# Graph-network edge stage: node-number row moved to PSUM, three product banks, a lower class limit, 38 early chunks

**Profile.** The page is one execution under the profiler, slowest core; times in us unless marked ns, Lnnn a source line. Parts: engine busy times, 40 slices in busy tenths (PEclk is TensorE's granted clock), DMA queues, the critical chain, the costliest instruction groups (busy, mean ns, idle before and its releaser), DMA issues. The chain is left out here.

```text
span 7343.1 us, 82225 instructions
## 1 busy us (share of the span) xinstructions
PE 4151.9 (57%) x24153; PEld 3361.2 (46%) x24154; DVE 3318.8 (45%) x7869; ACT 2319.5 (32%) x3091; POOL 2678.4 (36%) x2667
## 2 busy tenths in 40 slices
PE   4322731021111118989999698988931795565556
PEld 2111520010000006777777586868931794555554
DVE  5222630320000007988788766456820574444444
ACT  0000010000000005655555455557820673333333
POOL 4555057657777770000000000000067105555552
PEclk7665865555555559999999898988965897777777
DMA  9400000010000008947658287852433433333331
GB/s 360 165 0 0 0 2 0 0 35 12 16 18 16 18 18 311 369 162 267 236 179 289 93 288 218 290 178 87 149 118 101 129 119 104 106 104 107 107 99 54
DMA packets 356834, 903.64 MB, mean 123 GB/s; under 512 B 113103, under 2 KB 137793, under 8 KB 354380
## 3 DMA queue, kind: packets, MB, share of 16 engines
q1 hardware_dynamic: 212108, 640.65, 26.0%
q10 hardware_dynamic: 58353, 179.61, 6.5%
q0 software_dynamic: 86096, 79.98, 4.7%
HBM read 694.16 MB, written 205.84 MB: 123 GB/s over the span
## 5 line engine op out<-in xcount | busy, mean ns | idle before, releaser
L1665 POOL DMA_INDIRECT adj_t<-cell_val,cell_at x832 | 825.3, 992 | 461.7 <-issue 368.0
L701 DVE TENSOR_SCALAR_CACHE_REDUCE big<-ps 128x512 f16<-128x512 f16 (+2 forms) x724 | 430.1, 652 | 1246.4 <-remote 1199.2
L1725 POOL DMA_INDIRECT edges_halves<-local,gather_idx x832 | 881.1, 1059 | 263.3 <-issue 263.3
L1128 POOL DMA_INDIRECT big<-table,gather_idx x656 | 663.6, 1012 | 843.9 <-DVE stage L1257 334.9
L863 PE MATMUL ps<-tiles_r,stage_r 128*128 128x512 f32 x2028 | 809.7, 399 | 35.0 <-ACT tiles_r L796 27.9
L1730 POOL DMA_INDIRECT big<-edges_halves,pair_idx x8 | 7.7, 959 | 1776.9 <-DVEq L371 1774.8
L870 PE MATMUL ps<-stage,big 128*128 128x130 f32 x4046 | 500.7, 281 | 248.0 <-issue 232.4
L2043 PE MATMUL ps<-big,ident_h 128*128 128x104 bf16 (+1 forms) x2880 | 360.2, 256 | 455.9 <-issue 455.0
L870 PEld LDWEIGHTS ps<-stage,big 128*128 128x128 f32 x4046 | 484.2, 197 | 258.6 <-issue 254.7
L1128 POOL DMA_INDIRECT x_fm<-table,gather_idx x272 | 260.6, 958 | 921.1 <-DMA table<-cell_at 817.1
L2430 DVE TENSOR_TENSOR big<-ps,stage 128x1248 bf16<-128x1248 f32 x192 | 270.4, 1452 | 515.8 <-remote 367.9
(11 more groups left out here) (463 smaller groups left out, 8584.2 us busy)
## 6 DMA issues: line engine op xcount, KB each, us to landing
onehot<-adj_t SPq DMA_DIRECT2D x332, 512.0 KB
big<-adj_t SPq DMA_DIRECT2D x332, 512.0 KB
onehot<-adj_s SPq DMA_DIRECT2D x170, 512.0 KB
adj_t<-rows ACTq DMA_DIRECT2D x13, 6656.0 KB
adj_s<-big ACTq DMA_DIRECT2D x157, 512.0 KB
stage<-local_rows SPq DMA_DIRECT2D x116, 512.0 KB
big<-adj_s SPq DMA_DIRECT2D x84, 512.0 KB
x_fm<-adj_s SPq DMA_DIRECT2D x84, 512.0 KB
```

The lines of the kernel that those rows point to most:

```text
L701: last = nc.vector.tensor_scalar(turned[turn % RING][:, j, of, :].rearrange("p m c -> p (m c)"), flips[turn % 2][:, j, of, :].rearrange("p ...
L1128: return nc.gpsimd.indirect_dma_start(out, None, table[0:N, :], bass.IndirectOffsetOnAxis(gather_idx[:, t:t + 1], 0))
L1665: nc.gpsimd.indirect_dma_start(out, bass.IndirectOffsetOnAxis(cells[:, c:c + 1], 0), cell_val[:, c:c + 1], None).then_inc(S(name), 16)
L1725: nc.gpsimd.indirect_dma_start(edges_halves, bass.IndirectOffsetOnAxis(slot_at[:, at:at + 1], 0), slot_val[:, at:at + 1], None).then_inc(h ...
```

**Starting point.**

| | before |
|---|---|
| median of three runs | 7340.41 us |
| the profiled execution's own time | 7344.89 us |
| its span in the profile | 7343.1 us |
| mean granted TensorE clock | 0.745 of full speed |
| PE, DVE, ACT, POOL busy, whole span | 57%, 45%, 32%, 36% |
| last product of the attention pass (L870) starts | 6036.7 us |
| first and last one-hot of the edge stage (L1242) start | 6110.5 and 7249.9 us |
| 6200 to 6400 us: PE, DVE, ACT, POOL busy | 117.65, 95.42, 70.29, 110.35 us |

**Reference program.**

```python
# third layer, L2: attention over edges, then
x = _layernorm(x + _L2_gnn_ref(x, ..., edge_index))
# fourth layer, L3
src, dst = edge_index
e_in = concatenate([x[src], x[dst]], axis=-1)
edge_new = relu(e_in @ We1 + be1) @ We2 + be2
agg = segment_sum(edge_new, dst, num_segments=N)
x = _layernorm(x + x + _mlp(concatenate([x, agg]), Wn1, bn1, Wn2, bn2))
```

**Patch.** It does four things. `RANKS` goes from 5 to 4, so that `LATE_FROM` goes from 2048 to 1536 nodes. `EARLY` goes from 34 to 38 chunks, so that the loop has 19 turns in place of 17, and 2 direct chunks are left over in place of 14. In the attention pass the steps behind a finished group come at other turns, and the last ones (`x3_kept`, `p_products`, `p_kept`) now run one group behind the pass and no longer two. In the edge stage the node numbers 0 to 127 are copied once into PSUM bank 7, where the comparison that makes the one-hot tile reads them, and the target products rotate through banks 4, 5 and 6 in place of 4 to 7, with a wait for the half-chunk three before in place of four before.

```diff
-RANKS = 5
+RANKS = 4
-EARLY = 34
+EARLY = 38
+        iota_bank = ps[:, 7, 0:P]
...
-                    if t == 9 and MODES[p] == "att" and behind_two(n, i):
+                    if t == 3 and MODES[p] == "att" and behind_two(n, i):
                         p_stored(n - 2 + LOOPED * i, two_back(n, g, i))
...
-                    if t == 0 and behind_two(n, i):
-                        x3_kept(n - 2 + LOOPED * i, two_back(n, g, i))
-                    if t == 5 and behind_two(n, i):
-                        p_kept(n - 2 + LOOPED * i)
+                    if t == 10 and n > 0:
+                        x3_kept(n - 1 + LOOPED * i, GROUPS - 1 if isinstance(i, int) and n == 1 else g - 1)
+                    if t == 12 and n > 0:
+                        p_kept(n - 1 + LOOPED * i)
...
-                    if mode == "att" and n > 0 and t == 10:
+                    if mode == "att" and n > 0 and t == 6:
                         x3_flips(n - 1 + LOOPED * i)
-                    if mode == "att" and t == 1 and behind_two(n, i):
-                        p_products(n - 2 + LOOPED * i)
+                    if mode == "att" and n > 0 and t == 9:
+                        p_products(n - 1 + LOOPED * i)
...
+                self.at = x - 1 if x else h
...
+            def q_bank(self, g):
+                return ps[:, 4 + (2 * self.at + g) % 3, :]
...
-                    wait(pe, S("edge_pre"), 2 * (spot.u - 2) + g + 1)
+                    wait(pe, S("edge_pre"), 2 * spot.u + g - 3 + 1)
...
-                    iota[:, :].unsqueeze(1).to_broadcast([P, CH, P]),
+                    iota_bank.unsqueeze(1).to_broadcast([P, CH, P]),
...
+            chain(dve)(nc.vector.tensor_copy(iota_bank, iota[:, :]))
             hots(Spot(0, 0))
```

More of the change, by code:

```diff
@@ L756, in weighed @@
                                              scale=stage_nm[:, KT * t + m, P + 1:P + 2]).then_inc(S("weight_act"), 1)
-                    if t == 0 and behind_two(n, i):
-                        x3_kept(n - 2 + LOOPED * i, two_back(n, g, i))
-                    if t == 5 and behind_two(n, i):
-                        p_kept(n - 2 + LOOPED * i)
+                    if t == 10 and n > 0:
+                        x3_kept(n - 1 + LOOPED * i, GROUPS - 1 if isinstance(i, int) and n == 1 else g - 1)
+                    if t == 12 and n > 0:
+                        p_kept(n - 1 + LOOPED * i)
                     if t == 3 and n > 0:
                         att_relu(n - 1 + LOOPED * i, GROUPS - 1 if isinstance(i, int) and n == 1 else g - 1)
-                    if t == 8 and n > 0:
+                    if t == 6 and n > 0:
                         att_deviation(n - 1 + LOOPED * i, GROUPS - 1 if isinstance(i, int) and n == 1 else g - 1)
@@ L804, in matrix_act @@
             if MODES[p] == "att":
-                x3_kept(GROUPS - 2, GROUPS - 3)
                 att_relu(GROUPS - 1, GROUPS - 2)
                 att_deviation(GROUPS - 1, GROUPS - 2)
-                p_kept(GROUPS - 2)
                 x3_kept(GROUPS - 1, GROUPS - 2)
@@ L892, in matrix_pe @@
             if mode == "att":
-                p_products(GROUPS - 2)
                 x3_flips(GROUPS - 1)
@@ L1049, in body @@
                             att_inverse(n - 1 + LOOPED * i, before)
-                    if t == 6 and n > 0 and mode == "att":
+                    if t == 4 and n > 0 and mode == "att":
                         att_added(n - 1 + LOOPED * i, before)
-                    if t == 10 and n > 0 and mode == "att":
+                    if t == 7 and n > 0 and mode == "att":
                         att_normed(n - 1 + LOOPED * i, before)
@@ L1226, in body @@
                 for g in range(2):
-                    wait(pe, S("edge_pre"), 2 * (spot.u - 2) + g + 1)
+                    wait(pe, S("edge_pre"), 2 * spot.u + g - 3 + 1)
                     for u in range(4 * g, 4 * g + 4):
-                        last = nc.tensor.matmul(ps[:, 4 + 2 * h + g, (u % 4) * P:(u % 4 + 1) * P], ring_ohT[:, h * CH + u, :],
+                        last = nc.tensor.matmul(spot.q_bank(g)[:, (u % 4) * P:(u % 4 + 1) * P], ring_ohT[:, h * CH + u, :],
                                                 q_nm[:, bass.ds(blk[u] * P, P)], start=True, stop=True,
@@ L1257, in gathered @@
                     nc.vector.tensor_tensor(
-                        ring_e[:, h * CH + 4 * g:h * CH + 4 * g + 4, :].rearrange("p t e -> p (t e)"), ps[:, 4 + 2 * h + g, :],
+                        ring_e[:, h * CH + 4 * g:h * CH + 4 * g + 4, :].rearrange("p t e -> p (t e)"), spot.q_bank(g),
                         spot.rows()[:, 4 * g:4 * g + 4, :].rearrange("p t f -> p (t f)"), ALU.add).then_inc(S("edge_pre"), 1)
```

**Outcome.** The edit cost 0.71% of the run time.

The changed kernel takes 7392.02 us (median of 8 runs, 7385.94 to 7397.96), the kernel before 7339.04 us (8 runs, 7334.31 to 7346.81): a ratio of 1.0071, 95% interval 1.006 to 1.0082, so 53 us slower. The profiled execution took 7396.81 us, its span 7394.9 us, at a mean granted clock of 0.748 (before 0.745).

The account below looks back on a forecast made before the run. It took the hand-over, then the edge stage's loop of VectorE and TensorE, to bound the kernel, with slack in the gathers. 75 - 2 - 13 - 5 = +55 us gave 7395 us, range 7325 to 7430.

Parts of the forecast that it names:

- The hand-over: Between attention pass and edge stage: waiting for late early chunks starts the edge stage near 6180 us, 75 us later.
- four pairs of early chunks: Before the edge stage: 64 gathers wait for the whole table, at about 6050 us, and take some 88 us.
- the forecast's 8 us: Before the edge stage: estimated landing and storing after the four late pairs' gathers, to about 6147 us.
- the last 15 pieces of `x_fm`: Before the edge stage: filling stops at the 11th piece; the 15 left then take some 33 us.
- All 272 early gathers fit into the attention pass: Attention pass, kernel before: the gathers take 374 us, 1.37 us each, and end 300 us ahead of it.
- the sum had 2 us for that: End of the attention pass: storing table rows sooner gives perhaps 2 us, as the early gathers weren't late.
- Twelve closing chunks: Edge stage: gather-bound closing chunks at 10.9 us become loop chunks at 9.8, 13 us back.
- The comparison: Edge stage: reading PSUM, it should stay near 1.2 us.
- Gathers less disturbed by it: Edge stage: gathers less disturbed by the comparison give perhaps 5 us.
- The third bank's stricter wait: Edge stage: the wait falls where TensorE idles; no time was put on it.
- The rival: Edge stage: half the adds' idle goes, some 108 us, time about 7287 us; chance of over 0.2% faster 0.2.

**Why the prediction was right on the time and wrong in its terms.**

The forecast was 7395 us, 55 us slower; 53 us was measured. The main cause of the outcome is that an early gather is not hidden anywhere: four more early chunks, 32 gathers, lengthen the stretch from the first finished group of the attention pass to the edge stage by 43 us, 1.34 us each. The old kernel with 38 early chunks as the only change showed it (1005.5 us grew to 1048.5), and the same kernel with 22 showed the slope the other way (877.8 us, 1.33 us for each of 96 gathers). In the edge stage the longer loop with its fewer closing chunks gives 21.6 us back, and the comparison that reads PSUM loses 21.1 us again. In whole times, on the one chip where all were run, the changed kernel takes 43 us more than the kernel before: 14 by the early count alone, 24 by the PSUM row, and 5 by the class limit, the banks and the earlier table rows together. The row's price is not the same everywhere: on another chip the changed kernel with the old class limit and the old early count, which has the row too, took 8 us more than the kernel before (interval -2 to 13); why is not known.

**The hand-over, right in kind, a little small.** The prediction said that four pairs of early chunks would wait for the whole table, and that the edge stage would start 75 us later. The span between pass and edge stage grew by 87.0 us. The four pairs waited as forecast: their 64 gathers started from 6012.5 to 6094.2 us, 82 us in place of 88, and ScalarE, after 80.4 us of waiting, went on 7 us behind the last one (the forecast's 8 us came from no row). But the last 15 pieces of `x_fm` took 55 us (6101.2 to 6156.2) in place of 33. Six of them took the first 43 us, while and just after 32 direct gathers ran (started from 6097.8 to 6136.8), and the other nine 11 us. The prediction had divided the time of all 25 pieces evenly; in the kernel before, too, six of them took 40 of the 59 us in the same way. The edge stage itself started only 47.5 us later (6158.0 in place of 6110.5), since the pass had ended 39.5 us sooner.

**"All 272 early gathers fit into the attention pass": the step that failed.** They lie inside it in time, but it all but stands still under them: 245 products in 375 us with gathers, against 2513 in the next 285 us without. So with 32 gathers fewer inside the pass it became 43.6 us shorter, and the sum had 2 us for that. It follows that the lower class limit, through which the prediction came to four late pairs and so to the loss, is not a cause: with the limit put back and 38 early chunks kept, pass and hand-over together are 1048.5 us in place of 1048.9, and at 34 early chunks the kernel with the lower limit took 7379.5 us and the one with the old limit 7386.5, on one chip. The loss ahead of the edge stage belongs to the early count.

That the total came out was luck: two errors of opposite sign. Ahead of the edge stage the sum had 75 - 2 = 73 us, and 43.4 was measured, 30 too many; in the edge stage it had 13 + 5 = 18 us back, and the stage became 7.6 us longer, 26 too few.

The row that said it was on the page before. The larger group of TensorE's products in the pass (L870) stood idle on "issue" for 232.4 us:

```profile
L870 PE MATMUL ps<-stage,big 128*128 128x130 f32 x4046 | 500.7, 281 | 248.0 <-issue 232.4
```

And in the 375 us of the gathers TensorE was busy for 65.8 us, against 282.0 in the next 285.

**The edge stage: sizes and one sign.** Twelve closing chunks turned into loop chunks were to give 13 us; by the early count alone they gave 21.6. The comparison was to stay near 1.2 us, and it did (median 1214 ns against 1215). Gathers less disturbed by it were to give 5 us: they did get shorter (the mean went from 1023 to 954 ns), but the loop did not follow, and the PSUM row cost 21.1 us of edge stage and 24 us of the whole time. That price was measured on one chip. Shorter gathers were taken for a shorter loop although the prediction itself had read that GpSimd waits 277.6 us for freed slots; they only added to that wait (204.0 us in 600 with the PSUM row, 175.3 without).

**The third bank's stricter wait** was to fall where TensorE idles. In the changed kernel the eight products of each half-chunk do stand apart, and TensorE waits for VectorE's addition (L1261) there, 20.8 us in the 600 from 6300 to 6900 us; with the comparison from SBUF and the same banks it is 9.9. From the old kernel with 38 early chunks (edge stage 1117.8 us) to the changed one with the comparison from SBUF (1127.9) is 10.1 us; that is what the banks, the earlier table rows and the class limit cost there in sum; the banks alone were not run.

**The rival** in which the comparison's two SBUF operands hold up the gathers, and through them the adds, was half there: they do hold up the gathers, by some 70 ns in the mean. But freeing the gathers did not free the adds: these stood 250.4 us idle in 600 with the PSUM row, and 132.5 with both operands in SBUF.

On instruction supply: the Trainium skill, "Runtime: NRT & Kernel Launch", section "Instruction fetch mechanics", says that a sequencer streams its instructions in blocks of 16 KiB over a DMA queue of its own, and that crossing a block is mostly hidden. In the changed kernel's DMA view a queue with blocks of that size (q8; the view does not name its engine) moved 2 of them while the early gathers ran (5291 to 5617 us) and 25 in as much time without (5660 to 5990):

```profile
q0 software_dynamic: 9664, 30.36, 31.4%
q1 hardware_dynamic: 1214, 4.38, 4.3%
q14 instruction: 4, 0.03, 0.0%
q8 instruction: 2, 0.03, 0.0%
```

```profile
q1 hardware_dynamic: 15936, 46.41, 43.9%
q8 instruction: 25, 0.41, 0.5%
q14 instruction: 19, 0.16, 0.2%
```

If slow delivery of instructions were the cause, the standstill would follow; but an engine that stands still for another reason asks for few blocks too, and in the loop of the edge stage the same single steps appear while that queue moves no block at all (6300 to 7250 us). The granted clock does not start the standstill either: in the kernel before it was 1.00 of full speed (the 2.4 GHz level) from 5354 to 5364 us, when the gathers had begun and TensorE still did 86 products, and 0.50 (the 1.2 GHz level) from 5374 us on, after TensorE had gone over to single steps. What holds TensorE's sequencer up is left open.

**What to carry to other kernels.**

Work that lies in another engine's time is not yet hidden by it: take the busy time of the critical engine in the very stretch in which the "free" work runs, and compare it with the next stretch. When a term moves between two stages, sum the stages from a common start to a common end; here pass and hand-over changed by 44 and 87 us, and only their sum of 43 us is what the change costs there. And an early gather that costs 1.33 us where it is done has to save that much later: 38 early chunks alone lost 14 us against 34, and 22 were 22 us faster than 34. An engine that already waits for slots gains nothing from shorter work: the PSUM row made the gathers shorter and the kernel 24 us longer.

**What the runs showed of the hardware.**

While indirect gathers of 128 rows run one after the other, TensorE's sequencer gives out one instruction each 0.7 to 1.4 us, in steps, with no releaser that the profile shows; the attention pass, which takes 47.8 us for most groups, took 406 us before and 361 after for the group under the gathers. There the steps set in some 10 us behind the first gather and last some 9 us behind the last one: in the kernel before, gathers started from 5353.8 to 5727.4 us, and TensorE went in single steps, or in twos and threes, from 5363.9 to 5736.4. In the edge stage, too, TensorE still runs rows of 8 to 16 products beside the first gathers of a run (6641.2 to 6650.5 us in the changed kernel) and goes singly from 6651.1 on. The single steps end when the ring of four slots is full and GpSimd stops; this shows in the changed kernel's timeline:

```profile
6659.99 0.95 POOL L1131 DMA_INDIRECT big<-table,gather_idx  x1 [0.30 <-issue]
6660.25 0.29 PEld L1232 LDWEIGHTS ps<-big,stage 128*128 128x128 f32 x1 [2.50 <-issue]
6661.65 0.37 PE L1232 MATMUL ps<-big,stage 128*128 x1 [2.43 <-issue]
...
6663.77 3.06 PE L1232 MATMUL ps<-big,stage 128*128 x11 [0.34 <-issue]
...
6672.35 0.95 POOL L1131 DMA_INDIRECT big<-table,gather_idx  x1 [11.40 <-DVE stage L1261]
```

The last gather starts at 6660.0 us, the last single product at 6663.1, and from 6663.8 TensorE runs eleven products in a row.

A VectorE comparison with both operands in SBUF lengthens the direct gathers that it meets: the longest took 1.9 us with it and 1.07 us with the PSUM operand, and the mean was 1023 against 954 ns. The Trainium skill, "SBUF — State Buffer", section "Who interferes with whom", says that a VectorE instruction with two SBUF inputs contends with what GpSimd reads from SBUF, and in the same place that a probe saw no stall of DMA by `tensor_tensor`; here the gather's instruction on GpSimd, whose index lies in SBUF, lengthens, which fits the first; that the reading of the index is what is held up, or that the transfer itself is, no run here shows.
